# A decoder layer: another order of the setup, tile 2's gate ahead of the first down product, and transposes of the identity before the first weight panel

### What does this kernel compute?

```python
def ffn_topk(x, w_gate, w_up, w_down):       # x: 16 x 64 tokens of 512; I = 1376
    s = silu(einsum('bsh,ih->bsi', x, w_gate))
    k = I // 2
    _, idx = top_k(-abs(s), k)               # the k smallest magnitudes of each token
    s = set_zero(s, idx)
    s = s * einsum('bsh,ih->bsi', x, w_up)
    return einsum('bsi,hi->bsh', s, w_down)

x = layernorm(x + ffn_topk(x, ...))
x = layernorm(x + cross_attention(x, ctx, ctx, ...))   # 16 heads
x = layernorm(x + base_plus_routed_lora(x, ...))       # 8 experts, best 2
```

### What does the change do?

TensorE issues 8 transposes of the identity matrix before the first tile's x is transposed and 14 behind it, into a bank of which nothing is read. Tile 0's gate products start after the first panel; each later gate and up product is placed earlier against the panels, and the banks of the last up panel and the last down panel are others. The folded biases come after the first third of tile 1's gate product instead of before it. Tile 3's x is transposed, and tile 2's gate product done, ahead of tile 0's transposes and down product; tile 2's up product follows that. Tile 0's transposes use the banks of `up_ps` instead of those of `gate_ps`. ScalarE makes one small SiLU at the start, evaluates tile 0's SiLU before it takes out tile 1's x, and does all four counts of tiles 1 and 2 before the transposes it takes out for the down product. VectorE takes the low parts of x for tiles 1 to 3 earlier, and does tile 1's first search steps before tile 0's low parts.

```diff
--- before.py
+++ after.py
@@ -243,7 +243,7 @@
 
         def turned_bank(t, g):
 
-            return ps[:, g, :]
+            return ps[:, g if t else 3 + g, :]
 
         score_ps = [ps[:, 0, :], ps[:, 1, :]]
         ptr_ps = [ps[:, 2, :], ps[:, 3, :]]
@@ -362,6 +362,7 @@
         GATE_UP = range(0, unit_end[5])
         GATE, UP = range(0, unit_end[2]), range(unit_end[2], unit_end[5])
         DOWN = range(unit_end[5], unit_end[8])
+        UP_LAST = range(unit_end[4], unit_end[5])
         DOWN_PANELS = [range(unit_end[n - 1], unit_end[n]) for n in (6, 7, 8)]
         REST = range(unit_end[8], len(units_all))
         NUNITS = len(units_all)
@@ -373,6 +374,10 @@
         REST_BANKS = (0, 1, 2, 3, 0, 1, 2, 3, 5, 3, 4, 5, 3, 4, 5, 3, 4, 5, 3, 5, 3, 4, 2)
 
         def bank_of(u):
+            if u in UP_LAST:
+                return (4, 5, 7, 6)[u - UP_LAST[0]]
+            if u in DOWN_PANELS[2]:
+                return (7, 3, 4)[u - DOWN_PANELS[2][0]]
             if u in GATE_UP or u in DOWN:
                 return (3, 4, 5, 7)[u % 4]
             return REST_BANKS[u - REST[0]]
@@ -555,7 +560,9 @@
                     pool.wait_ge(sm["hT_mm"], 3 * (NT - 1))
                     vx_zeros(0)
                     vx_zeros(1)
-                if t >= 1:
+                if t == 2:
+                    rstd_("v1_done", "r1_done", 0)
+                if t >= 2:
                     rstd_("v1_done", "r1_done", t - 1)
 
             pool.wait_ge(sm["down_mm"], NT)
@@ -661,7 +668,9 @@
                     pe.wait_ge(sm["xT_lo"], 1)
                 if t == 2:
                     pe.wait_ge(sm["bias_done"], 2)
-                if t >= 3:
+                if t == 3:
+                    pe.wait_ge(sm["xT_lo"], 3)
+                if t >= 4:
                     pe.wait_ge(sm["y1_done"], t - 2)
                 for c in range(KC):
                     ins = nc.tensor.transpose(M0[:, c * P:(c + 1) * P], xs[:, t, c * P:(c + 1) * P], ident[:])
@@ -675,6 +684,8 @@
             def gate_part(t, n):
                 cols = slice(n * 512, min(I, n * 512 + 512))
                 for c in range(KC):
+                    if t == 0 and n == 0:
+                        pe.wait_ge(*evac_of(c))
                     ins = mm3(gate_ps[:, cols], [v[:, c, :] for v in xT2[t % 2]], [v[:, c, cols] for v in wg2],
                               c == 0, c == KC - 1)
                 if n == 2:
@@ -690,14 +701,14 @@
                 if n == 2:
                     ins.then_inc(sm["up_mm"], 1)
 
-            def gate_up(t):
+            def gate(t):
 
                 pe.wait_ge(sm["xT_lo"], t + 1)
                 pe.wait_ge(sm["silu_done"], t)
                 for n in range(3):
                     gate_part(t, n)
-                if t + 1 < NT:
-                    x_turn(t + 1)
+
+            def up(t):
                 pe.wait_ge(sm["prod_done"], t)
                 for n in range(3):
                     up_part(t, n)
@@ -706,7 +717,9 @@
 
             def h_turn_down(t, beside=()):
 
-                if t + 1 < NT:
+                if t == 0:
+                    pe.wait_ge(sm["prod_done"], 2)
+                elif t + 1 < NT:
                     pe.wait_ge(sm["silu_done"], t + 2)
                 pe.wait_ge(sm["masked"], t + 1)
                 for g in range(3):
@@ -717,7 +730,7 @@
                         m = min(P, I - i0)
                         ins = nc.tensor.transpose(bank[0:m, r * P:(r + 1) * P], prod[t % 2][:, i0:i0 + m], ident[:])
                     ins.then_inc(sm["hT_mm"], 1)
-                pe.wait_ge(sm["xT_lo"], min(t + 3, NT))
+                pe.wait_ge(sm["xT_lo"], 4 if t == 0 else min(t + 3, NT))
                 if t >= 1:
                     pe.wait_ge(sm["y1_done"], t)
                 for c in range(IC):
@@ -728,9 +741,10 @@
                     mm(M0[:, :], hT2[0][0:m, c, :], wdT2[0][0:m, c, :], start=False, stop=False)
                     if beside:
                         beside[c]()
-                    if t == 0 and c == 2:
-                        pe.wait_ge(sm["prod_done"], 2)
-                        panel_units(8)
+                    if t == 0 and 2 <= c <= 4:
+                        if c > 2:
+                            pe.wait_ge(sm["hT_low"], c - 2)
+                        turn_units(DOWN_PANELS[2][c - 2:c - 1], 0)
                     if t == 0 and c == 7:
                         pe.wait_ge(*evac_of(DOWN[-1]))
                 for c in range(IC):
@@ -740,40 +754,48 @@
                     ins = mm(M0[:, :], hT2[1][0:m, c, :], wdT2[0][0:m, c, :], start=False, stop=(c == IC - 1))
                 ins.then_inc(sm["down_mm"], 1)
 
+            def idle_turns(n):
+
+                for _ in range(n):
+                    nc.tensor.transpose(ps[:, 7, 0:P], ident[:], ident[:])
+
             def panel_units(n):
                 turn_units(range(unit_end[n - 1] if n else 0, unit_end[n]), 0)
 
             def panel_split(n):
                 pe.wait_ge(*evac_of(unit_end[n] - 1))
 
+            idle_turns(8)
             x_turn(0)
+            idle_turns(14)
             panel_units(0)
+            pe.wait_ge(sm["xT_lo"], 1)
+            gate_part(0, 0)
             panel_units(1)
-            pe.wait_ge(sm["xT_lo"], 1)
-            panel_split(0)
-            gate_part(0, 0)
             panel_units(2)
             panel_split(1)
             gate_part(0, 1)
             panel_units(3)
-            panel_units(4)
             panel_split(2)
             gate_part(0, 2)
-            panel_units(5)
-            x_turn(1)
-            pe.wait_ge(*evac_of(last_in(3, len(GATE_UP))))
+            panel_units(4)
+            pe.wait_ge(*evac_of(last_in(3, unit_end[4])))
             panel_split(3)
             up_part(0, 0)
-            interference_blocks()
-            pe.wait_ge(*evac_of(last_in(4, len(GATE_UP))))
+            panel_units(5)
+            pe.wait_ge(*evac_of(last_in(4, unit_end[5])))
             panel_split(4)
             up_part(0, 1)
+            pe.wait_ge(*evac_of(last_in(6, unit_end[5])))
+            x_turn(1)
+            interference_blocks()
             pe.wait_ge(*evac_of(last_in(5, len(GATE_UP))))
             panel_split(5)
             up_part(0, 2)
+            pe.wait_ge(sm["silu_done"], 1)
+            pe.wait_ge(sm["xT_lo"], 2)
+            gate_part(1, 0)
             folded_biases()
-            pe.wait_ge(sm["silu_done"], 1)
-            gate_part(1, 0)
             pe.wait_ge(sm["prod_done"], 1)
             pe.wait_ge(sm["bias_done"], 2)
             panel_units(6)
@@ -784,11 +806,17 @@
             for n in range(3):
                 pe.wait_ge(*evac_of(last_in(3 + n, unit_end[7])))
                 up_part(1, n)
-            for t in range(NT):
-                if 2 <= t + 1 < NT:
-                    gate_up(t + 1)
-                if t < NT - 1:
-                    h_turn_down(t)
+            x_turn(3)
+            gate(2)
+            h_turn_down(0)
+            up(2)
+            h_turn_down(1)
+            for t in range(3, NT):
+                gate(t)
+                if t + 1 < NT:
+                    x_turn(t + 1)
+                up(t)
+                h_turn_down(t - 1)
 
 
             def turn4(bank, src, done):
@@ -1151,10 +1179,12 @@
                                                bias=bias[:, 2 * half_ + f:2 * half_ + f + 1])
                 ins.then_inc(sm[done], 1)
 
+            act.wait_ge(sm["pool_const"], 1)
+            nc.scalar.activation(re[:, 0:1], ident[:, 0:1], ACT.Silu)
             x_evac(0)
             units_hi(act, GATE_UP)
+            silu(0)
             x_evac(1)
-            silu(0)
             for i in range(COUNTS):
                 count(0, i)
             units_hi(act, DOWN_PANELS[0])
@@ -1162,10 +1192,15 @@
             for t in range(NT):
                 if t + 1 < NT:
                     silu(t + 1)
-                    if t + 2 < NT:
+                    if t + 2 < NT and t != 1:
                         x_evac(t + 2)
                     count(t + 1, 0)
                     count(t + 1, 1)
+                if t < 2:
+                    count(t + 1, 2)
+                    count(t + 1, 3)
+                if t == 0:
+                    x_evac(3)
                 if t == NT - 1:
                     act.wait_ge(sm["up_mm"], NT)
                     units_hi(act, WK)
@@ -1177,7 +1212,7 @@
                 h_evac(t)
                 if t == 0:
                     units_hi(act, DOWN_PANELS[2])
-                if t + 1 < NT:
+                if 2 <= t < NT - 1:
                     count(t + 1, 2)
                     count(t + 1, 3)
 
@@ -1368,6 +1403,7 @@
                 step_(V.tensor_reduce(mcol[:], ident[:].rearrange("p (a m) -> p m a", m=M), AX.X, ALU.add))
                 step_(V.tensor_scalar(mcol[:], mcol[:], float(DK) ** -0.5, None, ALU.mult))
                 step_(V.tensor_scalar(alpha[:], alpha[:], 0.1, None, ALU.mult))
+                x_lo(1)
                 dve.wait_ge(sm["ints_up"], 1)
```

(12 more changed lines are left out.)

### What does the profiler show before the change?

The page is one execution under the profiler, slowest core; times in us unless marked ns, Lnnn a source line. Parts: engine busy times, 40 slices in busy tenths (PEclk is TensorE's granted clock), DMA queues, the critical chain, the costliest instruction groups (busy, mean ns, idle before and its releaser), DMA issues.

```text
span 556.0 us, 9009 instructions
## 1 busy us (share of the span) xinstructions
PE 530.5 (95%) x3188; PEld 457.0 (82%) x3188; DVE 384.9 (69%) x939; ACT 267.3 (48%) x497; POOL 111.3 (20%) x286
## 2 busy tenths in 40 slices
PE   3999899999999999999899999999999999999995
PEld 3898787888888888987788998889988899878763
DVE  2568775857777685886576657866587666878855
ACT  3576426163433527425644465345644455545531
POOL 6010103031220304000512031220322202221211
PEclk9999899999999999999999999999999999999998
DMA  8840020000000002723200001000000000000001
GB/s 242 278 166 2 1 77 2 0 1 0 2 1 1 0 1 87 270 24 114 77 1 1 1 1 39 20 2 19 2 2 19 1 3 20 2 19 2 21 0 39
DMA packets 15311, 21.66 MB, mean 39 GB/s; under 512 B 4952, under 2 KB 5464, under 8 KB 15264
## 3 DMA queue, kind: packets, MB, share of 16 engines
q1 hardware_dynamic: 15104, 21.06, 11.5%
q0 software_dynamic: 160, 0.01, 0.2%
HBM read 18.96 MB, written 2.10 MB: 38 GB/s over the span
## 4 chain that ended last, share of the span: by engine, by line
PE 84%; DVE 7%; issue 3%; ACT 2%; DMA 2%; POOL 0%; DVEq 0%; SPq 0%; POOLq 0%; ACTq 0%
PE ps L640 14%; PE ps L642 13%; PE ps L641 13%; PE ps L883 9%; PE ps L910 8%; PE ps L654 4%; PE ps L896 4%; PE ps L727 3%; PE ps L740 3%; PE ps L728 3%; DMA setup_d<-in_L_attn_w_gate 2%; PE ps L796 2%; PE ps L718 2%; PE ps L843 2%; PE ps L867 1%
## 5 line engine op out<-in xcount | busy, mean ns | idle before, releaser
L640 PE MATMUL ps<-ffn_w,ffn_x 128*128 128x512 f32 (+1 forms) x192 | 72.9, 380 | 0.0
L642 PE MATMUL ps<-ffn_w,ffn_x 128*128 128x512 f32 (+1 forms) x192 | 71.1, 370 | 0.0
L1189 ACT ACTIVATE attn_p<-attn_d 128x512 f32<-128x512 f32 x64 | 40.2, 628 | 64.2 <-DVE attn_d L1588 64.2
L641 PE MATMUL ps<-ffn_w,ffn_x 128*128 128x512 f32 (+1 forms) x192 | 71.0, 370 | 0.0
L883 PE MATMUL ps<-attn_d 128*128 128x256 f32 x256 | 67.1, 384 | 1.2 <-ACT attn_d L1224 0.6
L1579 DVE TENSOR_REDUCE smax<-ps 128x8 f32<-128x512 f32 x64 | 44.0, 688 | 30.6 <-PE ps L883 29.7
L1132 ACT ACTIVATE lbT<-ffn_mag,tneg 128x1376 fp8e4<-128x1376 f32 x32 | 46.2, 1443 | 18.1 <-POOL tneg L528 17.1
L883 PEld LDWEIGHTS ps<-attn_d 128*128 128x128 f32 x256 | 44.8, 190 | 8.6 <-issue 3.3
L910 PE MATMUL ps<-attn_vx,attn_d 128*128 128x66 f32 x384 | 49.2, 271 | 0.6 <-DVE attn_m L1614 0.5
L910 PEld LDWEIGHTS ps<-attn_vx,attn_d 128*128 128x128 f32 x384 | 46.6, 192 | 2.3 <-issue 1.2
L1588 DVE TENSOR_TENSOR attn_d<-ps,smax 128x512 f32<-128x512 f32 x64 | 44.3, 692 | 2.2
(11 more groups left out here) (246 smaller groups left out, 1189.8 us busy)
## 6 DMA issues: line engine op xcount, KB each, us to landing
setup_d<-in_L_attn_w_gate SPq DMA_DIRECT2D x2, 1024.0 KB, 9.2
out<-attn_d SPq DMA_DIRECT2D x8, 256.0 KB, 2.0
attn_m<-in_ctx SPq DMA_DIRECT2D x6, 256.0 KB, 2.9
setup_d<-in_L_attn_w_up SPq DMA_DIRECT2D x1, 1024.0 KB, 14.8
setup_a<-in_L_attn_w_up SPq DMA_DIRECT2D x1, 1024.0 KB, 17.1
setup_h<-in_L_attn_w_down SPq DMA_DIRECT2D x1, 1024.0 KB, 14.2
setup_a<-in_L_attn_w_down SPq DMA_DIRECT2D x1, 1024.0 KB, 5.2
xs<-in_x SPq DMA_DIRECT2D x1, 1024.0 KB, 6.2
```

Of the source, the lines that this page charges most:

```text
L640: mm(dst, a[1], b[0], start=first, stop=False)
L641: mm(dst, a[0], b[1], start=False, stop=False)
L642: return mm(dst, a[0], b[0], start=False, stop=last)
L1189: nc.scalar.activation(pr[g % 2], sub[g % 2], ACT.Exp).then_inc(sm["exp_done"], 1)
```

### How long did it take before?

| What | Value |
|---|---|
| Time, median of 3 runs (lowest, highest) | 558.13 us (556.44, 558.2) |
| Profiled execution's own time, and its span | 557.69 us, 556.0 us |
| TensorE matmul busy | 530.5 us (95%) |
| VectorE, ScalarE, GpSimd busy | 384.9, 267.3, 111.3 us |
| Share of the last chain: TensorE, VectorE, ScalarE, DMA | 84%, 7%, 2%, 2% |

### Faster or slower?

Run time went down by 1.4%.

The changed kernel takes 549.28 us in the median of 4 runs (549.2 to 549.46), the kernel before 557.29 us (4 runs, 555.16 to 558.2). The ratio, estimated from all runs of both, is 0.9864 with an interval of 0.984 to 0.9888: faster by 1.4%, inside the range that was stated. The spans of the two profiled executions are 556.0 and 547.6 us.

A forecast was written before the change was run, and what follows sets the result against it. The prediction took TensorE, busy 95% of the span, as the bound. Start, biases and middle summed to 3.1 - 1.0 + 5.2 = 7.3 us, from 558.1 to about 550.8 us, between 548.3 and 553.6 us.

The forecast's parts named there:

- The bound: Whole kernel: TensorE, busy 95% of the span, is the limit, so only its holes and slow stretches count.
- The middle: Around tile 0's masked product and first sum: two waits and a stretch of lower clock disappear, together 5.2 us gained.
- a wait of 2.0 us: TensorE's wait for tile 0's masked product, to be filled by tile 2's gate: 2.0 us gained.
- a wait of 1.5 us: Wait of x's transposes for the first sum, gone as tile 3's x is turned before the first down product: 1.5 us.
- The clock's term: Behind the wait for tile 0's masked product, granted clock 0.55 for 3.80 us: a cost of 1.7 us goes.
- The start: At the gate weight's panels, where TensorE waits 5.1 us in all: net 3.1 us gained.
- 2.88 - 1.2 = 1.7 us: First gate product, 2.88 us, runs inside the wait for the second panel; about 1.2 us taken back for evacuations ending last.
- 1.4 us to the idle transposes: If idle transposes raise the clock early, the second panel's transposes fall from 3.30 to 1.91 us: 1.4 us gained.
- The biases: They lose the cover of the tile-1 gate product, so the next panel waits for copies: 1.0 us lost.
- The way to a slower time: New vector and scalar order delays tile 1's mask, wait and lower clock return, idle transposes fail: about 560 us; slower 0.02.

The follow-up runs named there:

- the setup part alone: The changed kernel with the order of tiles 1 to 3 put back as before, new setup order and idle transposes kept: 554.22 us, ratio 0.9964.
- the middle alone: The kernel before with tile 3's x turned and tile 2's gate ahead of tile 0's down product, no idle transposes: 551.59 us, ratio 0.9905.

### Why was the prediction right?

The kernel fell from 557.29 to 549.28 us, by 8.0 us. The main cause is the middle of the first part: tile 2's gate product and the transposes of tile 3's x now run where TensorE waited for tile 0's masked product and, later, for tile 0's sum. With this part alone the kernel before fell by 5.3 us (ratio 0.9905, interval 0.9867 to 0.9942; 4.5 us in the medians). The rest is the setup: with the setup part alone it fell by 2.0 us (ratio 0.9964).

**The bound.** The prediction took TensorE as the limit and counted only its holes. That held: its busy time stayed at 530.5 and 530.9 us, and what went away were waits.

**The middle, forecast at 5.2 us.** The terms were a wait of 2.0 us, a wait of 1.5 us, and 1.7 us for a stretch in which the granted clock was 0.55. Both waits are gone from the changed kernel's trace, and the clock in that stretch is 1.00. From the first down panel's transposes to tile 1's transposes of the masked product the trace is 92.97 - 44.43 = 48.54 us long before and 85.04 - 41.51 = 43.53 us after: 5.0 us. Two kernels that keep both waits, but kept the clock at 1.00 in the profiled execution, split this sum: with the setup part alone the stretch takes 47.11 us, with the idle transposes alone added to the kernel before 47.17 us. So the two waits were worth 3.6 us, as forecast, and the fallen clock 1.4 us, a little less than forecast. That the clock is a term of its own was shown apart from the wait: with 14 useless transposes in the wait, and the mask as late as ever, the kernel before gained 1.6 us (interval 0.5 to 2.7), the clock behind the wait stayed at 1.00, and the stretch took 47.16 us.

**The clock's term is a mean, not a certainty.** The prediction took 1.7 us from one profiled execution. The same 2.0 us wait left the clock at 1.00 in two profiled kernels (the setup part alone, the idle transposes alone) and took it to about half in two others (the kernel before, and the one with idle transposes around the first panel). Over whole runs the mean granted clock was 0.990 to 0.996 in all 35 further runs of the kernel before, 0.994 or less in 34 of them, and 0.997 to 0.999 in the four of the changed kernel. The last microseconds, in which TensorE has no work, take 0.001 to 0.004 off this mean in the profiles, so a fall while it works is the rule before the change. The clock does not explain the spread of the times by itself: runs of the kernel before with a mean clock of 0.993 or 0.994 took from 554.62 to 559.05 us, and the kernel with the useless transposes in the wait, which keeps the 1.5 us wait, still spread over 3.5 us, while the changed kernel spread over 0.26 us and the middle alone over 0.7 us.

**The start, forecast at 3.1 us before the biases.** The net was right, the split was not, and there the prediction was partly lucky. It gave 2.88 - 1.2 = 1.7 us to the first gate product, moved into the wait for the second panel, and 1.4 us to the idle transposes. The profiled executions measure each part by two marks, the start of tile 0's second gate product (the second third of its columns, which follows the third panel) and the end of the setup, in executions with the usual arrival of the first panel:

| Setup | Second gate product starts | Setup ends |
|---|---|---|
| Old order | 19.45, 19.66 us | 43.48, 43.67 us |
| New order, no idle transposes | 18.34 us | 43.47 us |
| Old order, idle transposes | 17.59 us | 41.61 us |
| New order, idle transposes | 16.37, 16.68 us | 41.51, 41.82 us |

Ahead of the biases the new order alone gives 1.1 to 1.3 us, the idle transposes alone 1.9 to 2.1 us, and both 2.8 to 3.3 us. At the end of the setup the new order's share is gone again, to the biases, and what is left is that of the idle transposes. They work through the transposes of the first two panels: 16 take 3.67 or 3.68 us for the first and 3.30 to 3.68 us for the second in the old setup without them, and 1.91 to 2.07 us with them.

In the times it takes more than the idle transposes. With the old order TensorE waited 2.09 us for the second panel, and the median was 1.4 us above the kernel before: the profiled run was the fastest of ten, and the nine others had a lower mean granted clock (0.987 to 0.993 against 0.999). With the new order, and the same old middle, the mean clock was 0.993 to 0.997 and the time fell by 2.0 us. That the 2.09 us wait is what cost the clock is likely but not shown: when it was filled with 18 more idle transposes the median came down by 2.4 us, but no further than a ratio of 0.9986 whose interval holds 1. No run joins the idle transposes to the new middle under the old setup order, so whether the new order is needed once the middle's waits are gone stays open.

The Trainium skill's page "TensorE: Matmul & The Clock Gate", in Part 1 on the clock gate, says that the throttled state is the default and that activity releases it. By their durations the traces agree: the same 16 transposes took 3.68 us behind an idle engine and 1.91 us behind the idle transposes. The granted clock does not show it; in the windows' rows it stands at 1.00 in both.

**The biases, forecast at 1.0 us lost.** Right in place and size: 0.97 us of wait ahead of the first down panel, until VectorE's last copy ends, since the gate product that covered the copies of the biases now runs before them. The start's net of 2.1 us is what was measured for the setup part alone, 2.0 us (interval 0.8 to 3.2).

**Where the sum is off.** It came to 7.3 us; the two halves measured by themselves make 7.3 us too by their ratios, and the whole 8.0 us in the medians and 7.6 us by the ratio, with an interval from 6.2 to 8.9 us. In the pair of traces the setup looks larger, 2.92 us, because the first panel came about a microsecond later in that execution of the kernel before. That is not the change's doing.

**The way to a slower time.** The prediction named a late mask of tile 1, as four counts and part of the search now stand ahead of the first low parts. It did not happen, but it was near. The changed kernel's VectorE finishes that mask at 82.42 + 1.65 = 84.07 us, and TensorE wants it at 85.04 us (timeline):

```profile
82.42 1.65 DVE L1509 SCALAR_TENSOR_TENSOR ffn_prod<-ffn_mag,thr,ffn_prod 128x1376 f32<-128x1376 f32 x1 [1.22 <-issue]
```

### What carries over to other kernels?

Price a wait of the bounding engine together with the clock behind it: here 2.0 us of standing still cost 1.4 us more in the profile where the clock fell, and useless transposes in the wait won 1.6 us back. Idle transposes before the first panel brought the setup's end forward by 1.9 us in a profile, but paid in the median only together with real work moved into the next wait. So look at the mean granted clock of every run beside the profile of one: here the profiled run was the only one of ten that kept its clock. Before a difference between two traces is put down to a change, compare an early mark that the change can't touch, such as the arrival of the first transfer, over several executions.

### What was not expected of the hardware?

Waits of the same 2.0 us left the granted clock at 1.00 in two profiled executions and were followed by 0.55 (over 3.8 us) and 0.51 (over 2.0 us) in two others; the lowest rows there read 0.50, the lower of the clock's two levels. At the kernel's start the granted clock reads 1.00 although 16 transposes take 3.67 us there and 1.91 us later: there the durations tell of the slow start, and the clock's row does not. The changed kernel, without waits in the middle, repeats to 0.26 us in 4 runs, where the kernel before ranged from 554.93 to 559.05 us in 22.
